# Order of projections, sends and the last rows in an attention kernel: theta stored ahead of g, g turned by quads, sends over 128 partitions, sums 14 steps behind the scores

## What was changed

- LEAD goes from 17 to 14 and HIGH_LAG from 15 to 12; `prob_high` waits only for the two cells that its quads come from, no longer for all 8 of the unit.
- `send`: each of the four DMAs of a cell writes 128 partitions x 1 KB instead of 32 partitions x 4 KB; `g_f` is laid out to match, so each eighth of g can be turned as soon as two of its pieces are copied.
- Theta's projections and stores come ahead of most of g's; the turns of g come at steps 12 to 18.
- The last row's exponents and flips come every second step; the low parts of the last 12 quads go from GpSimd to VectorE.
- The last block: its x has a buffer of its own and is fetched early, and its output, residual and statistics go by halves of 256 queries.
- Layer 1's weights are loaded ahead of the stored x1 blocks and rounded before the last half's output; the centring of its output weights comes after the second block's maximum.

```diff
-    LEAD = 17
-    EXP_LAG, FLIP_LAG, HIGH_LAG = 4, 5, 15
-    SUMS_AT, INV_AT, WEIGH_AT = 13, 22, 26
-    NL_AT, OUT_AT, RES_AT, AFFINE_AT = 35, 40, 42, 37
-    STORE_AT, FETCH_AT = 39, 43
-    TURN_AT = 13
+    LEAD = 14
+    EXP_LAG, FLIP_LAG, HIGH_LAG = 4, 5, 12
+    SUMS_AT, INV_AT, WEIGH_AT = 13, 20, 23
+    NL_AT, OUT_AT, RES_AT, AFFINE_AT = 32, 37, 39, 34
+    STORE_AT, FETCH_AT, FETCH_LAST_AT = 36, 40, 114
+    LAST_AFFINE_AT, LAST_SUMS_AT = 126, 136
+    HALF_HIGH_AT, HALF_LOW_AT, HALF_OUT_AT = 136, 137, 141
...
-               (("g", 0),), (("g", 1),), (("theta", 2),), (("theta", 3), ("g", 2)),
-               (("g", 3), ("theta", 4)), (("theta", 5),), (("theta", 6), ("g", 4)), (("theta", 7),),
-               (("g", 5), ("g", 6)), (("g", 7),))
+               (("g", 0), ("g", 1)), (("theta", 2), ("theta", 3)), (("theta", 4), ("theta", 5)),
+               (("theta", 6), ("g", 2)), (("g", 3),), (("theta", 7),), (("g", 4),), (("g", 5),), (("g", 6),),
+               (("g", 7),))
+
+    TURNS = (12, 13, 14, 14, 15, 16, 17, 18)
+
+    STORES = {1: (2, 3), 2: (4, 5), 3: (6,), 5: (7,)}
+    DVE_LOW_FROM = CELLS - 12
...
+    def behind(self, s, lag):
+
+        last = CELLS - ROW_CELLS
+        if s - lag < last:
+            return [s - lag] if s >= lag else []
+        c, odd = divmod(s - lag - last, 2)
+        return [last + c] if not odd and c < ROW_CELLS else []
...
+            tiles = slice(c * CELL // P, (c + 1) * CELL // P)
             for a in range(P // QB):
-                sp.dma_start(self.pT[c * QB:(c + 1) * QB, r % self.SLOTS, a, :, :].bitcast(F32),
-                             self.cells[a * QB:(a + 1) * QB, n % self.RING, :].rearrange("p (k q) -> p k q", q=QB)
+                sp.dma_start(self.pT[:, r % self.SLOTS, a, tiles, :].bitcast(F32).rearrange("p k q -> p (k q)"),
+                             self.cells[a * QB:(a + 1) * QB, n % self.RING, :].rearrange("i (d x) -> i d x", d=P // QB)
...
+            if n == self.FETCH_LAST_AT:
+                sp.wait_ge(sh.scored, (NCK - 1) * BLOCK)
+                sp.dma_start(self.x_last[:], x_v[:, :, tokens(NCK - 1)]).then_inc(self.x_last_loaded, 16)
...
-        sp.wait_ge(sh.scored, CELLS).then_inc(sh.ring_free, 1)
+        sp.wait_ge(sh.scored, CELLS)
+        load_weights()
         sp.wait_ge(sh.x1_stored, 16 * self.KEPT)
-        for b in range(self.KEPT):
-            sp.dma_start(xs[:, :, tokens(b)], x1_d[b]).then_inc(sh.x1_loaded, 16)
-        fetch_x(NCK - 1)
+        load_x1(4)
+        load_x1(5)
+        for b in range(4):
+            load_x1(b)
...
-        for m in range(CELLS):
+        for m in range(self.DVE_LOW_FROM):
             prob_low(m)
...
-            if j == 0:
-                for n in range(u * UNIT_CELLS, (u + 1) * UNIT_CELLS):
-                    act.wait_ge(*self.sent(n))
+            if j % 2 == 0:
+                for t in range(2):
+                    act.wait_ge(*self.sent(u * UNIT_CELLS + t * ROW_CELLS + j // 2))
...
-        residual_part(NCK - 1)
-        out_high(NCK - 1)
+            if s == self.LAST_AFFINE_AT:
+                last_residual_part()
+            if s == self.HALF_HIGH_AT:
+                out_high_half(0)
+        weights_high()
+        out_high_half(1)
...
+        def prob_low(m):
+            u, j = divmod(m, UNIT_QUADS)
+            dve.wait_ge(self.ph_ready, m + 1)
+            p = self.turned(u, slice(j * QUAD, (j + 1) * QUAD))
+            high = self.ph[:, m % 2, :, :].rearrange("p k (a q) -> p a k q", q=QB)
+            tt(p, p.bitcast(F32), high.bitcast(F32), ALU.subtract).then_inc(self.pl_late, 1)
...
+        residual_half(0)
         weigh(UNITS - 1)
-        for k in range(KT):
-            residual(NCK - 1, k)
-        x1_stats(NCK - 1)
+        out_low_half(1)
+        residual_half(1)
```

More of the change, by code:

```diff
@@ L49, in __init__ @@
         self.eps = sb("eps", [P, 1])
-        self.bst = sb("bst", [P, KT, NCK, 6])
+        self.bst = sb("bst", [P, KT, NCK + 1, 6])
         self.mv = sb("mv", [P, KT, 2])
@@ L57, in __init__ @@
         self.scored = ctx.enter_context(nc.semaphore("scored"))
+        self.x1_first = ctx.enter_context(nc.semaphore("x1_first"))
         self.x1_loaded = ctx.enter_context(nc.semaphore("x1_loaded"))
         self.x1_stored = ctx.enter_context(nc.semaphore("x1_stored"))
-        self.ring_free = ctx.enter_context(nc.semaphore("ring_free"))
     def chunk_stats(self, dve, c, x):
@@ L125, in __init__ @@
         self.cells = sb("cells", [P, self.RING, CELL])
-        self.th = sb("th", [P, 2, 2, CK], F32R)
+        with ExitStack() as until_last:
+            self.th = sb("th", [P, 2, 2, CK], F32R, of=until_last)
+        self.x_last = sb("x_last", [P, KT, CK])
+        sb("x_last_pad", [P, 2, CK])
         self.wout_h = sb("wout_h", [P, C], F32R)
@@ L137, in __init__ @@
         with ExitStack() as early:
+            self.th_out = sb("th_out", [P, self.STAGED, 2, CK], F32R, of=early)
             self.w_raw = sb("w_raw", [P, KT, 3, CH], of=early)
@@ L141, in __init__ @@
             self.w_l = sb("w_l", [P, KT, 3, CH], F32R, of=early)
-            self.th_out = sb("th_out", [P, self.STAGED, 2, CK], F32R, of=early)
             sb("early_pad", [P, 2 * L - 3 * KT * 3 * CH - C - self.STAGED * 2 * CK], of=early)
@@ L148, in __init__ @@
                 self.x_l[c] = sb(f"x_l{c}", [P, KT, CK], F32R, of=early)[:]
-            self.g_f = sb("g_f", [P, L // P, ROW_CELLS, QB], of=early)
+            self.g_f = sb("g_f", [P, L // P, P], of=early)
         self.gT_h = sb("gT_h", [P, L // P, P], F32R)
@@ L197, in __init__ @@
         self.pl_ready = sem("pl_ready")
+        self.pl_late = sem("pl_late")
         self.ph_used = sem("ph_used")
@@ L209, in __init__ @@
         self.res_done = sem("res_done")
+        self.x_last_loaded = sem("x_last_loaded")
+        self.x_last_ready = sem("x_last_ready")
     def over_end(self, u):
@@ L219, in turned, with low_done @@
         return self.pT[:, slot:slot + 2, :, at, :].rearrange("p t a ... -> p (t a) ...")
+    def low_done(self, m):
+        if m < self.DVE_LOW_FROM:
+            return self.pl_ready, m + 1
+        return self.pl_late, m - self.DVE_LOW_FROM + 1
     def cell(self, n):
@@ L238, in theta, with turns @@
         return self.th_out[:, (b - 2) % self.STAGED, 0, :], self.th_out[:, (b - 2) % self.STAGED, 1, :]
+    def behind(self, s, lag):
[4 more added lines that the diff above has]
+        return [last + c] if not odd and c < ROW_CELLS else []
+    def turns(self, s):
+        return [i for i in range(NCK) if self.TURNS[i] == s]
     def between(self, s):
@@ L245, in x1_tile, with sync @@
         return self.xr[:] if b < self.KEPT else xs[:, :, tokens(b)]
-    def sync(self, sp, x_v, wth, wph, wg, wout, par, th_d, x1_d, xs):
+    def sync(self, sp, x_v, wth, wph, wg, wout, par, th_d, x1_d, xs, load_weights):
         sh = self.sh
@@ L287, in fetch_x @@
         def fetch_x(b):
-            if 0 < b <= self.KEPT:
+            if b > 0:
                 sp.wait_ge(sh.x1_stored, 16 * b)
-            elif b > self.KEPT:
-                sp.wait_ge(self.res_done, KT * b)
             sp.dma_start(self.xr[:], x_v[:, :, tokens(b)]).then_inc(self.xr_loaded, 16)
         for n in range(CELLS):
+            for b in self.STORES.get(n, ()):
+                store_theta(b)
             send(n)
-            if 1 <= n < NCK - 1:
-                store_theta(n + 1)
             if n == 12:
@@ L307, in sync, with load_x1 @@
                 fetch_x(b + 1)
+            if n == self.FETCH_LAST_AT:
+                sp.wait_ge(sh.scored, (NCK - 1) * BLOCK)
+                sp.dma_start(self.x_last[:], x_v[:, :, tokens(NCK - 1)]).then_inc(self.x_last_loaded, 16)
+        def load_x1(b):
+            sp.dma_start(xs[:, :, tokens(b)], x1_d[b]).then_inc(sh.x1_loaded if b < 4 else sh.x1_first, 16)
         for n in range(CELLS - self.RING, CELLS):
             sp.wait_ge(*self.sent(n))
-        sp.wait_ge(sh.scored, CELLS).then_inc(sh.ring_free, 1)
+        sp.wait_ge(sh.scored, CELLS)
+        load_weights()
         sp.wait_ge(sh.x1_stored, 16 * self.KEPT)
-        for b in range(self.KEPT):
-            sp.dma_start(xs[:, :, tokens(b)], x1_d[b]).then_inc(sh.x1_loaded, 16)
-        fetch_x(NCK - 1)
+        load_x1(4)
+        load_x1(5)
+        for b in range(4):
+            load_x1(b)
     def pool(self, pool):
@@ L370, in pool @@
                 out_low(b)
-        out_low(NCK - 1)
     def pe(self, pe):
@@ L428, in turn_g @@
             if i == 0:
-                pe.wait_ge(self.g_copied, NCK)
                 pe.wait_ge(self.thl_ready, NCK)
+            pe.wait_ge(self.g_copied, i // 2 * 2 + 2)
             if i >= 2:
@@ L434, in turn_g @@
                 ins = pe.transpose(psM[:, i % 2, j * P:(j + 1) * P],
-                                   self.g_f[:, i * QUAD + j, :, :].rearrange("p c q -> p (c q)"), sh.ident[:])
+                                   self.g_f[:, i * QUAD + j, :], sh.ident[:])
```

(138 more changed lines are left out.)

## The program it belongs to

```python
# layer 0 (s = gate * groupnorm(x)), Ch = 128
theta = einsum('oc,ncl->nol', theta_w, s) + theta_b      # phi and g in the same way
attn  = softmax(einsum('nci,ncj->nij', theta, phi), axis=-1)     # 4096 x 4096
nl    = einsum('ncj,nij->nci', g, attn)
x     = x + s + einsum('oc,ncl->nol', out_w, nl) + out_b
# layer 1
qkv = einsum('bchw,oc->bohw', groupnorm(x), w_qkv)       # 8 heads of 32
q = softmax(q, axis=2) * scale; k = softmax(k, axis=3); v = v / n
context = einsum('bhdn,bhen->bhde', k, v)
y = einsum(w_out, einsum('bhde,bhdn->bhen', context, q)) + b_out
x = x + (y - mean) * rsqrt(var + eps) * g
```

## The kernel as it stood

| what | value |
|---|---|
| time, median of 3 runs | 584.33 us (584.23 to 584.62) |
| profiled execution: its time, its span | 585.7 us, 584.0 us on the slowest core (cores 580.6 to 584.0 us) |
| busy share of the span | PE 92%, DVE 76%, ACT 68%, POOL 64% |
| granted TensorE clock, whole span | 0.986 to 0.989 of full speed |
| chain of waits that ended last | PE 79%, DVE 6%, POOL 4%, DMA 3%, ACT 2% |
| PE busy in 15 us from 430 / 445 / 460 / 475 us | 10.0 / 14.0 / 12.1 / 13.5 us |
| pT<-cells, 512 DMAs of 128 KB | 3.4 us from issue to landing (median) |
| centring of layer 1's output weights on DVE | 2.83 us from 477.96 us; behind it PE waits 1.37 us |

### Its profile

How to read it: one execution, slowest core, us unless ns; L and a number is a source line. 1 busy time by engine, 2 the same in 40 slices (tenths; PEclk the granted TensorE clock), 3 DMA queues, 4 the chain that set the end, 5 groups by cost and what they waited for, 6 DMA issues and landing times.

```text
span 584.0 us, 9328 instructions; the slowest of 8 cores (580.6 to 584.0 us)
## 1 busy us (share of the span) xinstructions
PE 539.8 (92%) x3284; PEld 476.2 (82%) x3284; DVE 444.2 (76%) x712; ACT 396.2 (68%) x615; POOL 372.0 (64%) x206
## 2 busy tenths in 40 slices
PE   0699998999999999999999999999977799999994
PEld 0677877999999889989989998998966588988973
DVE  3656879989889789979889988988921085577668
ACT  3434658878977877887887787787873526556544
POOL 5440006788988978889897897898898832234110
PEclk9999999999999999999999999999998899999998
DMA  8301788999879998998998998898896400000003
GB/s 216 108 2 36 226 258 172 216 217 207 197 183 228 206 215 216 216 209 214 219 211 211 224 202 208 218 217 172 216 207 174 158 0 1 1 1 1 1 1 144
DMA packets 36207, 92.39 MB, mean 158 GB/s; under 512 B 9152, under 2 KB 10816, under 8 KB 36160
## 3 DMA queue, kind: packets, MB, share of 16 engines
q1 hardware_dynamic: 36160, 91.79, 66.6%
HBM read 16.26 MB, written 8.39 MB: 42 GB/s over the span
## 4 chain that ended last, share of the span: by engine, by line
PE 79%; DVE 6%; POOL 4%; DMA 3%; ACT 2%; SPq 2%; issue 2%; DVEq 0%; ACTq 0%
PE psA L379 10%; PE psA L383 9%; PE psA L380 9%; PE psO L466 9%; PE psO L468 9%; PE psO L477 9%; PE l_ps L1067 5%; POOL pT L363 4%; PE l_ps L1057 3%; PE l_ps L1110 2%; DMA cells<-in_x 2%; PE l_ps L1134 1%; DVE cells L783 1%; SPq L273 1%; PE l_ps L1091 1%
## 5 line engine op out<-in xcount | busy, mean ns | idle before, releaser
L363 POOL TENSOR_TENSOR pT<-pT,ph 128x1024 fp32r<-128x1024 f32 x104 | 249.1, 2407 | 95.5 <-ACT ph L600 94.8
L773 DVE TENSOR_SCALAR_CACHE_REDUCE cells<-psA 128x1024 f32<-128x1024 f32 x128 | 154.6, 1208 | 34.3 <-PE psA L383 21.0
L783 DVE STREAM_TRANSPOSE cells<-cells 128x1024 f32<-128x1024 f32 x128 | 158.1, 1235 | 3.7 <-ACT cells L548 3.7
L600 ACT ACTIVATE ph<-pT 128x1024 fp32r<-128x1024 f32 x104 | 110.0, 1058 | 64.6 <-PE psO L468 49.4
L548 ACT ACTIVATE cells<-cells,nm 128x1024 f32<-128x1024 f32 x128 | 145.8, 1139 | 5.0 <-DVE nm L778 5.0
L466 PE MATMUL psO<-ph,gT_h 128*128 128x256 f32 x512 | 129.0, 285 | 4.0 <-ACT ph L600 4.0
L468 PE MATMUL psO<-ph,gT_l 128*128 128x256 f32 x512 | 127.8, 283 | 0.0
L379 PE MATMUL psA<-phi_h,th 128*128 128x512 f32 x256 | 103.5, 404 | 3.4 <-DVE cells L773 2.5
L466 PEld LDWEIGHTS psO<-ph,gT_h 128*128 128x128 f32 x512 | 97.5, 190 | 10.8 <-ACT ph L600 6.4
L468 PEld LDWEIGHTS psO<-ph,gT_l 128*128 128x128 f32 x512 | 97.4, 190 | 4.6
L383 PE MATMUL psA<-phi_l,th 128*128 128x512 f32 x256 | 100.6, 393 | 0.0
(11 more groups left out here) (185 smaller groups left out, 763.8 us busy)
## 6 DMA issues: line engine op xcount, KB each, us to landing
pT<-cells SPq DMA_DIRECT2D x512, 128.0 KB, 3.4
cells<-in_x SPq DMA_DIRECT2D x8, 512.0 KB, 10.9
xr<-in_x SPq DMA_DIRECT2D x8, 512.0 KB, 6.1
th_d<-th_out SPq DMA_DIRECT2D x6, 512.0 KB, 3.6
th<-th_d SPq DMA_DIRECT2D x6, 512.0 KB, 6.4
x_d<-xr SPq DMA_DIRECT2D x6, 512.0 KB, 3.5
l_xs<-x_d SPq DMA_DIRECT2D x6, 512.0 KB, 9.4
out_y<-l_xs SPq DMA_DIRECT2D x3, 512.0 KB, 2.8
```

Of the source, the lines that this page charges most:

```text
L363: ins = pool.tensor_tensor(p, p.bitcast(F32), high.bitcast(F32), ALU.subtract)
L600: ins = act.activation(self.ph[:, m % 2, :, :].rearrange("p k (a q) -> p a k q", q=QB), self.turned(u, at).bitcast(F32), ACT.Copy)
L773: ts_(self.cell(n), self.score_tile(n), 1.0, None, ALU.mult, ALU.max, accum_out=self.mx[:, r % 2, c:c + 1]).then_inc(self.evaced, 1)
L783: dve.transpose(self.cell(n), self.cell(n)).then_inc(self.flipped, 1)
```

## Timing with the edit

Slower: a run takes 0.57% more time than it did.

The changed kernel takes 588.27 us (median; 587.09 us at the lowest) against 584.56 us for the kernel before: ratio 1.0057, 95% interval 1.0044 to 1.007. It is slower by about 3.3 us, where a gain of 15.7 us had been forecast. The ratios leave out executions in which one die ran slower at a visibly lower granted clock; the medians include them.

What follows compares the result with a forecast made beforehand. It took TensorE as the bound while scores are made and VectorE as the drain's new bound; 13.5 (drain) + 2.7 (halves) - 2.5 (weights' wait) + 2 (centring, start) = 15.7 us gained, so 568.6 us, range 562 to 576 us.

Steps and rivals of the forecast that it cites:

- the stretch with scores: While scores are made, TensorE is busy throughout and no matmul is taken away, so the change gains nothing there.
- the drain: From last score to last weighing: low parts moved from GpSimd to VectorE; last weighing near 449 us, 13.5 us earlier.
- Three quads moved ahead of the last score: With a lead of 14, three quads (4.3 us) precede the last score, which ends near 422.4 us.
- The load of VectorE: After the last score: 12 low parts, 4 flips, about 4 us of residual and statistics, some 24 us, the new bound.
- The end after the last weighing: Last weighing to end of statistics, 6.7 us before: halves gain 2.7 us, ScalarE's wait for layer 1's weights returns 2.5.
- the halves: Last block's work by halves: last weighing to end of statistics takes 4 us instead of 6.7, a gain of 2.7.
- The rival it named: Sends in 1 KB packets cost 10% more, bound all 128 steps, add some 25 us: about 594 us; slower 0.07.
- the centring of the output weights: Layer 1: taking this centring out of the way gains about 1 us.
- A smoother start: At the start of the kernel: may gain another 1 us.

## Review

### Why the prediction was wrong

**The main cause: each output projection waits for ScalarE, because the change left one step where two were needed.** The new schedule has TensorE transpose the inverse sums at step 36 and make a block's output at step 37 (38 and 40 before). Between them ScalarE must copy the transposed sums out of the PSUM tile that the output overwrites, and that copy stands in its queue behind an exponent of 1.14 us and a rounding of 1.06 us. TensorE stood still at each of the six outputs in the stretch with scores, 1.0 us each and 6.0 us in all; the kernel before had no wait there. At the seventh output, in the drain (the work after the last score), it waited 2.9 us, but the kernel before already waited 3.5 us there. Widening the distance by one step in the changed kernel, a change of one constant, took it from 588.27 to 578.25 us, 1.1% below the kernel before. Narrowing it by one step in the kernel before made that 1.9% slower, 596.56 us.

**The step that failed: that the stretch with scores stays as it is.** The prediction argued that TensorE is busy throughout, that no matmul is taken away, and that the stretch therefore does not gain; that it could lose by the new schedule was priced at nothing. A full engine cannot gain, but it can lose: every constant of the schedule had moved, and the distances between them were not gone through. Three quads moved ahead of the last score should have put its end at 422.4 us. It came at 429.8 us, and at 422.4 us once the distance was restored. That the two agree to the tenth is partly luck, as they are single cores: over the eight cores the last score moved on average by 3.9 us instead of 4.3 us. Of the 7.4 us lost, 6.0 us are the six waits; for the rest the trace shows no wait, though it went when the distance was restored.

**The term that was mis-sized: the drain.** The prediction took VectorE, which now makes the low parts of the last 12 quads in place of GpSimd, for the bound of the drain. The last weighing was forecast at 449 us; with the distance restored it ended at 455.0 us, a gain of 7.5 us on the kernel before instead of 13.5 us. The load of VectorE was right: 24 us were forecast, and it was busy for 23.12 us between its first and its last low part. What was wrong is when that load begins and what comes around it:

```profile
421.71 1.50 ACT L682 ACTIVATE x_last<-x_last,ab 128x512 f32<-128x512 f32 x2
...
426.85 1.04 ACT L656 ACTIVATE ph<-pT 128x1024 fp32r<-128x1024 f32 x1
...
427.13 2.38 POOL L399 TENSOR_TENSOR pT<-pT,ph 128x1024 fp32r<-128x1024 f32 x1
...
427.93 2.67 DVE L886 TENSOR_TENSOR pT<-pT,ph 128x1024 fp32r<-128x1024 f32 x1 [2.30 <-ACT ph L656]
```

```profile
450.87 2.36 DVE L886 TENSOR_TENSOR pT<-pT,ph 128x1024 fp32r<-128x1024 f32 x2
```

```profile
427.93:453.23 25.30, 20.75 (x151) 18.81 (x152) 23.12 (x24) 16.97 (x22) 1.58 (x1) 1.00 0.53 125
```

These are rows of the changed kernel with the distance restored; in the last one the third figure with a count is VectorE's busy time. The forecast let VectorE's work begin with the last score and allowed 2.6 us for latency. But a low part needs ScalarE's rounding of its quad first, and ScalarE was busy without a gap from 420.74 to 427.89 us, with exponents, roundings and 1.50 us on the last block's x (L682). VectorE's first low part waited 2.30 us for that rounding and began 5.5 us after the last score (on every core). From there to the end of its last one were 25.3 us, with 2.2 us of idle time in them, and 1.8 us more to the end of the last weighing: 422.4 + 5.5 + 25.3 + 1.8 = 455.0 us. The spacing of the last row's exponents and flips is not what holds the weighing: without it the last weighing ended within 1 us of the same time. Whether moving the 1.50 us on the last block's x out of ScalarE's way would start VectorE earlier, no run here shows.

**The end after the last weighing: nearly right in its sum, and the wait was foreseen.** The prediction said that ScalarE would wait for layer 1's weights ahead of the last half, and gave back 2.5 of the 2.7 us that the halves gain, so 6.5 us instead of 6.7 us. The changed kernel took 6.2 us. TensorE waited 3.7 us there on the slowest core, 1.8 to 5.2 us on the others, against 1.2 us before. But moving the rounding of these weights behind that half gained nothing (589.53 us), since on the slowest core the statistics then waited 2.47 us for the blocks of x1 behind the same load, and the clock-keeping matmuls took 5.47 instead of 2.84 us. The load of the weights is issued when the last send has landed. With the distance restored, putting the last row's exponents and flips back to every step sent the load off 3.1 us earlier and gave 573.7 us instead of 578.25 us; from the last weighing to the end of the statistics it then took 4.1 us, near the 4 us that the prediction had for the halves before it gave any back. The spacing of that row is the second loss in the change, about 4.5 us, and the prediction had no term for it. One thing was left untested: the rounding waits for both loads of layer 1's weights but reads only the first, which landed 1.7 us before the second on the slowest core of the changed kernel (465.0 and 466.7 us).

**Clock.** The prediction left the granted clock out, and it is no main cause. TensorE is granted half the clock (0.50, the 1.2 GHz level) for some us in both kernels around the wait ahead of the last output: from 463 to 469 us in the kernel before, and from 472 to 475 us in the changed one, after a wait of 3.7 us. On the slowest core this fell onto the 12 clock-keeping matmuls ahead of layer 1, which took 4.44 us instead of 2.84 us:

```profile
472.31 2.84 PE L72 MATMUL l_ps<-l_wf,grp 128*128 128x256 f32 x12
```

```profile
474.06 4.44 PE L72 MATMUL l_ps<-l_wf,grp 128*128 128x256 f32 x12
```

(before, then after.) On six of the eight cores they took 2.84 us after the change as well, and over the whole span the slowest core was granted 0.983 against 0.987.

**The rival it named fell.** It held that 1 KB packets could slow the queues by 10% and add 25 us. With the wide sends alone in the kernel before the time was 584.07 us, the DMA share of a steady stretch 0.83 instead of 0.95, and a send landed in 2.8 instead of 3.3 us. The 25 us were too many by the prediction's own figures: 10% on a share of 0.95 makes 1.045, which over the 320 us or so of full stretch is some 14 us, an estimate. The Trainium skill, "SBUF — State Buffer", section "Door 1: The DMA port swizzle", says that the rate depends on how many of 16 ports the partitions reach, and that partitions 0 to 31 reach 8 of them and all 128 reach 16. The shorter landing agrees for the side that is written; the side that is read has 32 partitions in both kernels, and no run here separates the ports from the packet size.

**The small terms.** Moving the centring of the output weights out of the way was put at 1 us: layer 1 took 107.4 us from its first product instead of 109.2 us. So 1.9 us were gained there; no run isolates how much of it is the centring. A smoother start was put at 1 us. With the distance restored the last score came on average 3.9 us later than in the kernel before, where three quads are 4.3 us, so no more than some 0.4 us of it can be seen, which is within the spread of the cores.

In sum, the missing step at the outputs costs some 10 us, of which 7.4 us fall before the last score and 3.0 us in the drain, and the spacing of the last row some 4.5 us. Without these two the rest of the change is worth about 11 us (573.7 us), not 15.7.

### What to carry to other kernels

When a schedule is re-timed by constants, list for each hand-over the steps between the maker and the taker, and count what stands in the queue of the engine between them; the profile of a saturated engine shows no idle time that warns of a distance at its minimum. Look there for the slack instead: here the copy was over 1.6 us before its taker. A wait at the same instruction in every period, as here at the first matmul of each output (the trace put most of these down to "issue"), is worth testing as such a distance; one constant does it. In a drain, ask when the new bound starts, and not only how much work it has, then what the last transfer releases, and get that transfer out early: here moving the work behind it only passed the wait on.

### What the runs showed of the hardware that was not expected

- 128 KB from 32 partitions of SBUF went faster as 128 pieces of 1 KB onto all partitions than as 32 pieces of 4 KB onto 32: 2.7 to 2.8 against 3.3 to 3.4 us to landing.
- VectorE's low part of 128x1024 took 1.2 us, but 2.66 us where GpSimd did the same kind of work at the same time. This happened once in the kernel, at the start of the drain:

```profile
434.51 2.37 POOL L399 TENSOR_TENSOR pT<-pT,ph 128x1024 fp32r<-128x1024 f32 x1
435.31 2.66 DVE L886 TENSOR_TENSOR pT<-pT,ph 128x1024 fp32r<-128x1024 f32 x1 [2.30 <-ACT ph L656]
```

These are rows of the changed kernel's timeline. VectorE starts 0.8 us after GpSimd and ends at 437.97 us, 1.1 us after GpSimd ended at 436.88 us, nearly the whole of the 1.2 us that such a low part takes alone; the same is seen on all eight cores. This fits VectorE doing its work only after GpSimd's. The Trainium skill, "SBUF — State Buffer", section "Who interferes with whom", says that a VectorE instruction with two inputs in SBUF contends with a GpSimd instruction that reads SBUF, for a shared pair of ports that only one of them holds at a time; the trace agrees.
